# A fused layer on one core: the chunked linear attention computed on halves of 64 tokens, with its state in 32x32 blocks

## The chip, the cores and the metric

The kernel runs on one core of a Trainium2 chip. The metric is the device time of one execution in microseconds (us), as the median of several executions. The shorter one wins.

## What is computed

The reference is one layer on 1024 tokens of width 256, in float32:

```python
xn = _layernorm(x, axis=-1)
x = x + attention(xn) + ffn(xn)
```

The attention is a linear recurrence. Each of 16 heads of width 16 keeps a 16x16 state and walks over the tokens:

```python
S = S * b_t[..., None, None] + pk_t[..., :, None] * v_t[..., None, :]
z = z * b_t[..., None] + pk_t
numer = jnp.einsum('bhd,bhde->bhe', pq_t, S)
denom = jnp.sum(pq_t * z, axis=-1, keepdims=True) + EPS
```

`pq` and `pk` are `elu(rope(.)) + 1` of the queries and keys, `b_t` is a clipped sigmoid of a gate. The feed-forward part is a gated MLP of inner width 1024 (`silu(x @ gate_w) * (x @ up_w) @ down_w`) plus a product-key lookup that picks 8 of 512 experts per token.

## The kernel before

The program is written out per engine: one block each for TensorE, VectorE (DVE), ScalarE (ACT), GpSimd (POOL) and SyncE, and semaphores between them. Each engine runs its list strictly in order.

The front normalises the 8 groups of 128 tokens, transposes them into `xnT`, and makes the queries and keys of 3 chunks (`queries_keys`, L680) and the values and gates of all 8 (`v_and_z`, L672). Large weights are split into a high and a low part, and `product` (L639, matmul at L645) makes three passes of one-instruction matmuls of 512 columns. All other products are plain float32, which the profile shows as two matmul instructions each, with a weight load before each.

After the front comes a list written out by hand, `ORDER` (L49): 73 units of work, one letter and number each. `g`, `u` and `h` are gate, up and expert products (6 matmuls of 512 columns), `k` queries and keys, `r` and `t` routing, `p` transposes of expert probabilities, `d` the down products (L803), `o` the last products (L814, L817), which add the attention output and the experts. TensorE runs the units in this order. The other engines walk the same list (`for n, (kind, i) in enumerate(ORDER)`) and do what belongs to unit n; the table `AT` (L56) says at which n each of the smaller steps of routing, decay and weight splitting stands.

The attention is woven into the list by chunk c of 128 tokens. `Z_AT[c]` and `T_AT[c]` name the unit at which its steps start, each later step one unit further on:

- `denominators` (L718), `key_sums` (L1035), `query_dot` and `query_scale` (POOL), `query_weights` (L1044) make the scaled queries; `key_scale` scales the keys.
- Step 0: `head_transposes` (L733) puts queries and keys with heads on the partitions; ACT copies them out (`copy_heads`).
- Step 2: `scores` (L744) multiplies keys by queries, 8 matmuls that use 32 rows of the array, all 128 columns of it, and stream 256 columns (two masked copies of 128 queries). The four row blocks write four banks (3 to 6). Right behind it `chunk_update` (L763) multiplies keys by values with the whole array, 2 matmuls of 128 columns, into bank 7.
- Steps 2 and 3: `mask` (L1055) multiplies the scores of each bank (128x512) by the causal mask on VectorE, and `chunk_sum` (L1064) takes the update out of bank 7, multiplied by the block pattern and the decay.
- Step 4: `outputs` (L773) multiplies the state by the queries (2 whole-array matmuls of 128 columns) and adds the masked scores times the values: 16 matmuls that use all 128 rows and 32 columns of the array and stream 128 columns, into bank 6. ACT copies the result out (`copy_y`, L554).
- Step 5: `advance_state` (L1073) brings the 128x128 state of each half of the heads forward on VectorE.

A state is kept as a 128x128 matrix in which only the blocks of 16x16 on the diagonal are not zero.

## Time and profile before

| what | value |
|---|---|
| median of 3 runs (lowest to highest) | 191.18 us (191.06 to 192.11) |
| the profiled execution, its own time | 191.38 us |
| its span, from the first to the last instruction | 189.6 us |
| TensorE busy | 173.3 us (91%), 1144 matmuls |
| VectorE busy | 122.4 us (65%) |
| ScalarE busy | 70.8 us (37%) |
| GpSimd busy | 72.9 us (38%) |
| granted TensorE clock, mean | 1.000 |

Times in the profile are microseconds from the start of the span, durations of single instructions nanoseconds (ns) where marked as means. PE is TensorE's matmuls and PEld its weight loads. Matmuls are pipelined, so the duration of one is longer than the distance to the next; what a burst costs is read from the distance between starts. The chain of waits is the work followed back from the last instruction. L758 stands for line 758 of the kernel.

### The profile page before, as it was taken

The page shows a single profiled execution, that of the slowest core. Times are in us where ns is not written, and L with a number is a line of the kernel's source. Part 1 is how long each engine was busy: PE and PEld are TensorE (multiplying, and loading weights), DVE is VectorE, ACT ScalarE, POOL GpSimd, SP SyncE. Part 2 cuts the span into 40 slices and gives each one's busy share as a digit, 9 for nine tenths or more (in the row PEclk, how much of TensorE's full clock was granted, in tenths as well). Part 3 has the DMA queues.
Part 4 walks back from the last instruction along what each step waited for, and adds up shares of the span by engine and source line. Part 5 has one row for each costly group of instructions (what it writes and reads, how often), then busy time and mean ns, then how long its engine had stood idle before and what let it go on. Part 6 is the DMA issues. An engine that isn't in the chain of part 4 may idle for free.

```text
span 189.6 us, 3161 instructions
## 1 busy us (share of the span) xinstructions
PE 173.3 (91%) x1144; PEld 142.0 (75%) x1144; DVE 122.4 (65%) x310; ACT 70.8 (37%) x139; POOL 72.9 (38%) x88
## 2 busy tenths in 40 slices
PE   0297899999997999999999999999999999999993
PEld 0275788888865777798878878868877878999892
DVE  2798948499999999969497549455418246231130
ACT  2457597984174846601700091312231232000000
POOL 6013930746219444272494936906650200000000
PEclk9999999999999999999999999999999999999999
DMA  5999500000001020010010100000010000000101
GB/s 200 262 409 425 233 5 2 0 0 0 0 3 55 2 59 0 0 57 3 0 55 3 55 0 2 3 0 0 3 55 0 0 3 0 0 3 0 55 0 55
DMA packets 3758, 9.53 MB, mean 50 GB/s; under 512 B 448, under 2 KB 848, under 8 KB 3616
## 3 DMA queue, kind: packets, MB, share of 16 engines
q1 hardware_dynamic: 3456, 8.93, 12.5%
q0 software_dynamic: 144, 0.35, 1.1%
q8 instruction: 9, 0.15, 0.3%
q10 hardware_dynamic: 144, 0.07, 0.1%
q14 instruction: 5, 0.04, 0.1%
HBM read 8.29 MB, written 1.05 MB: 49 GB/s over the span
## 4 chain that ended last, share of the span: by engine, by line
PE 68%; DVE 12%; issue 7%; POOL 5%; ACT 4%; DMA 2%; POOLq 0%; DVEq 0%; ACTq 0%
PE bank L645 26%; PE bank L803 15%; PE bank L817 7%; PE bank L814 4%; PE bank L758 3%; PE bank L785 3%; POOL ropeA L367 2%; PE bank L769 2%; PE bank L794 2%; DVE tops L958 2%; DMA work<-x 2%; PE bank L741 2%; PE bank L780 2%; PE bank L653 1%; PE bank L728 1%
## 5 line engine op out<-in xcount | busy, mean ns | idle before, releaser
L803 PE MATMUL bank<-down,mid 128*128 128x256 f32 x128 | 28.6, 379 | 0.0
L803 PEld LDWEIGHTS bank<-down,mid 128*128 128x128 f32 x128 | 24.7, 196 | 2.3
L645 PE MATMUL bank<-early_p,xnT 128*128 128x512 f32 (+1 forms) x96 | 22.2, 376 | 4.1 <-DVE early_p L939 2.1
L645 PE MATMUL bank<-xnT,gate_p 128*128 128x512 f32 x96 | 25.7, 403 | 0.0
L645 PE MATMUL bank<-xnT,up_p 128*128 128x512 f32 x96 | 25.0, 399 | 0.0
L645 PEld LDWEIGHTS bank<-early_p,xnT 128*128 128x128 f32 x96 | 16.1, 203 | 8.0 <-DVE early_p L939 2.5
L1061 DVE TENSOR_TENSOR early<-bank,cst 128x512 f32<-128x512 f32 x32 | 20.4, 682 | 0.4 <-PE bank L758 0.4
L645 PEld LDWEIGHTS bank<-xnT,gate_p 128*128 128x128 f32 x96 | 17.4, 188 | 4.1 <-issue 0.4
L645 PEld LDWEIGHTS bank<-xnT,up_p 128*128 128x128 f32 x96 | 17.5, 189 | 3.8 <-issue 0.2
L1033 DVE TENSOR_TENSOR mid<-sil,bank 128x512 f32<-128x512 f32 x16 | 10.9, 678 | 13.9 <-ACT sil L542 9.2
L367 POOL TENSOR_TENSOR ropeA<-ropeA,phi 128x256 f32<-128x256 f32 x16 | 13.1, 847 | 13.9 <-DVE phi L902 13.8
L542 ACT ACTIVATE sil<-bank 128x512 f32<-128x512 f32 x16 | 9.6, 599 | 23.3 <-PE bank L645 16.0
L817 PE MATMUL bank<-ue,coef 128*128 128x256 f32 x64 | 15.1, 379 | 0.0
L562 ACT ACTIVATE yT<-bank 128x256 f32<-128x256 f32 x8 | 3.1, 384 | 32.0 <-PE bank L785 32.0
L381 POOL TENSOR_TENSOR qz<-phi,zt 128x256 f32<-128x256 f32 x8 | 7.0, 874 | 18.1 <-DVE zt L1041 18.0
L431 POOL TENSOR_TENSOR prob<-prob,yw 128x512 f32<-128x512 f32 x8 | 10.8, 1346 | 7.5 <-DVE prob L1023 7.5
L817 PEld LDWEIGHTS bank<-ue,coef 128*128 128x128 f32 x64 | 12.2, 190 | 1.6
L645 PE MATMUL bank<-xnT,deT 128*128 128x512 f32 x48 | 13.1, 408 | 0.0
L1095 DVE TENSOR_TENSOR phi<-bank,phi 128x256 f32<-128x256 f32 x8 | 3.4, 422 | 15.0 <-PE bank L803 15.0
L388 POOL TENSOR_TENSOR phi<-phi,qscale 128x256 f32<-128x256 f32 x8 | 5.0, 622 | 17.0 <-DVE qscale L1053 17.0
L1100 DVE TENSOR_TENSOR phi<-bank,phi 128x256 f32<-128x256 f32 x8 | 3.4, 424 | 11.8 <-PE bank L817 11.7
L645 PEld LDWEIGHTS bank<-xnT,deT 128*128 128x128 f32 x48 | 8.7, 188 | 1.8 <-issue 0.2
(136 smaller groups left out, 310.7 us busy)
## 6 DMA issues: line engine op xcount, KB each, us to landing
work<-x SPq DMA_DIRECT2D x4, 256.0 KB, 5.3
prob<-w_gu SPq DMA_DIRECT2D x2, 512.0 KB, 10.5
mid<-w_gu SPq DMA_DIRECT2D x2, 512.0 KB, 11.7
down<-w_down SPq DMA_DIRECT2D x1, 1024.0 KB, 14.1
phi<-x SPq DMA_DIRECT2D x4, 256.0 KB, 2.7
out<-phi SPq DMA_DIRECT2D x4, 256.0 KB, 2.0
early<-w_vr SPq DMA_DIRECT2D x1, 528.0 KB, 8.5
early<-w_qk SPq DMA_DIRECT2D x1, 512.0 KB, 3.9
```

Of the source, the lines that this page charges most:

```text
L367: g.tensor_tensor(a[:, :, s, :], a[:, :, s, :], b[:, :, 1 - s, :], ALU.add).then_inc(S["rot_ready"], 1)
L381: g.tensor_tensor(qz[:], phi[:, c, 0:HID], zt[:, c % 2], ALU.mult).then_inc(S["qz_ready"], 1)
L431: g.tensor_tensor(prob[:, b], prob[:, b], yw[:, q].unsqueeze(1).broadcast_to([P, NXI, NKEY]), ALU.mult).then_inc(S["prob1_ready"], 1)
L542: a.activation(sil[:, u % 2], place("gate", u)[:], ACT.Silu).then_inc(S["silu_ready"], 1)
L645: mm = t_.matmul(out_, lhs(a), rhs(b), start=i == 0, stop=i == n - 1)
L758: mm = t_.matmul(bank[3 + tile][:, u * 2 * P:(u + 1) * 2 * P], k_plain(c)[at, u, :], q_masked(c)[at, u, :, :].rearrange("p o n -> p (o n)" ...
L785: mm = t_.matmul(bank[6][TILE * tile:TILE * tile + TILE, u * P:(u + 1) * P], vpad[:, c, 4 * u + tile, o * D:o * D + TILE], sc[:, tile // 2 ...
L803: mm = t_.matmul(place("down", g)[:, 0:HID], mid[:, m, group_cols(g, HT)], down[:, m, :], start=m == 0, stop=m == MC - 1)
L814: t_.matmul(o, yT[:, k, group_cols(g, HT)], wo[:, k, :], start=k == 0, stop=False)
L817: mm = t_.matmul(o, coef[:, g % 2, e, :], ue[:, e, :], start=False, stop=e == EC - 1)
L1033: v.tensor_tensor(mid[:, u % MC, :], sil[:, u % 2], place("up", u)[:], ALU.mult).then_inc(S["mlp_ready"], 1)
L1061: v.tensor_tensor(sc[:, half, b, :].rearrange("p (i n) -> p i n", n=P), bank[3 + tile][:].rearrange("p (i n) -> p i n", n=P), con("causal" ...
```

## The change

Scores, masks and outputs are made on two halves (`s`) of 64 tokens. A score of a query in the second half with a key of the first half is no longer formed. Instead there is a state between the halves: the state at the chunk's start plus the first half's update. The state is kept as 32x32 blocks (a pair of heads each), twice per chunk and in two alternating copies.

- `scores`: 16 matmuls with 32 rows, 64 columns of the array and 128 streamed columns, where there were 8 with 32 rows, 128 columns and 256 streamed.
- `chunk_update`: 16 matmuls with 64 rows, 32 columns of the array and 32 streamed, where there were 2 of the whole array. It now runs for the last chunk too, for its first half only.
- `outputs`: 16 matmuls of state by queries with 32 rows, 32 columns and 64 streamed (8 in chunk 0), where there were 2 of the whole array; and 32 of values by scores with 64 rows, 32 columns and 64 streamed, where there were 16 with 128 rows and 128 streamed. The two halves go to banks 3 and 4.
- On VectorE a `mask` covers 256 columns where it covered 512; `mid_state` and `advance_state` are five instructions of 64 columns at step 3, in place of four of 128 at steps 2 and 5. `copy_y` is two copies.
- `ORDER` is a permutation of the same 73 units; `T_AT`, `Z_AT` and `AT` have new places; the lists of the front on VectorE, ScalarE and GpSimd are in a new order.

```diff
+SUBS = 2
+SUB = P // SUBS
...
-ORDER_TEXT = """h0 k3 r0 g0 r1 g1 t0 u0 u1 t1 h1 g2 g3 h2 h3 u2 g4 u3 k4 g5 u4 k5 u5 g6 u6 g7 u7 k6 d0 d1 d2 p0 o0 p1 k7 p2 o1
-o2 g8 p3 h4 d3 u8 u9 g9 h5 h6 h7 u10 g10 o3 u11 g11 g12 g13 g14 u12 u13 u14 g15 u15 p4 d4 o4 p5 p6 d5 d6 o5 o6 p7 d7 o7"""
+ORDER_TEXT = """r0 k3 t0 g0 r1 h0 t1 u0 g1 u1 g2 h1 g3 u2 h2 g4 k4 u3 u4 g5 u5 h3 g6 g7 k5 u6 u7 k6 d0 d1 d2 p0 g8 o0 p1 k7 o1
+p2 d3 p3 o2 g9 o3 u8 h4 g10 g11 u9 h5 u10 h6 h7 g12 u11 u12 g13 g14 g15 u13 u14 u15 p4 d4 p5 d5 o4 p6 d6 p7 o5 o6 d7 o7"""
...
-Z_AT = (11, 13, 22, 26, 33, 38, 45, 53)
-T_AT = (16, 20, 25, 29, 37, 42, 50, 56)
-MANY_BANKS = 14
-AT = dict(best0=5, best1=8, best_at0=10, best_at1=13, best_pairs=13, mark_pairs=15, indices=15, match_x=18, sums=20, rank_y=(18, 24, 25, 29), prob_mask=(30, 31, 32, 34, 39, 41, 46, 50), pair_sums=10, exponents=9, weigh=17, count_x=20, scale_xw=28, prob=(31, 32, 33, 37, 42, 45, 46, 52), bias=(19, 28, 39, 48), window=19, gate_decay=0, beta_T=4, scan=2, decay_T=6, dec=5, keep=2, scale0=5, scale1=5, gu2_hi=0, gu3_hi=2, gu2_lo=5, gu3_lo=4, feature3=7)
...
+Z_AT = (10, 12, 22, 26, 33, 40, 49, 55)
+T_AT = (16, 20, 25, 29, 37, 47, 51, 58)
+MANY_BANKS = 15
+AT = dict(best0=3, best1=9, best_at0=4, best_at1=9, best_pairs=9, mark_pairs=10, indices=12, match_x=20, sums=20, rank_y=(15, 25, 27, 29), prob_mask=(25, 29, 30, 34, 37, 38, 42, 43), pair_sums=5, exponents=5, weigh=15, count_x=22, scale_xw=29, prob=(29, 32, 33, 34, 38, 46, 47, 54), bias=(21, 28, 47, 49), window=18, gate_decay=1, beta_T=3, scan=2, decay_T=4, dec=3, keep=5, scale0=0, scale1=10, gu2_hi=1, gu3_hi=4, gu2_lo=11, gu3_lo=7, feature3=14)
...
-        state = sb("state", [P, HG, P])
+        state = sb("state", [P, 2, SUBS, HG, TILE])
...
-        sc = early[:, 0:2048].rearrange("p (s b n) -> p s b n", s=2, b=2)
+        sc = early[:, 0:2048].rearrange("p (s b n) -> p s b n", s=2, b=4)
...
+        upd = sb("upd", [P, SUBS, HG, TILE])
+        score_bank = bank[3:7]
+        update_at = (bank[7][:, 0:HG * TILE], bank[6][:, 2 * P:2 * P + HG * TILE])
+        output_at = tuple(bank[3 + s][:, 2 * P:3 * P] for s in range(SUBS))
...
             weights_hi()
+            rotate(0)
             split_weights(pool, g, 0)
-            rotate(0)
             rotate(1)
             rotate(2)
...
-                a.activation(yT[:, :, at:at + P], bank[6][:, 0:HID].rearrange("p (u n) -> p u n", u=HG), ACT.Copy).then_inc(S["yT_ready"], 1)
+                for s in range(SUBS):
+                    a.activation(yT[:, :, at + s * SUB:at + s * SUB + SUB], output_at[s].rearrange("p (u n) -> p u n", u=HG), ACT.Copy).then_inc(S["yT_ready"], 1)
...
@@ -572,31 +578,31 @@
             xnT_hi(0)
             xnT_hi(1)
             root(1)
+            root(2)
             normalise_even(1)
-            root(2)
             xnT_hi(2)
-            normalise_even(2)
             xnT_hi(3)
             root(3)
+            weights_hi(0)
+            normalise_even(2)
+            xnT_hi(4)
+            xnT_hi(5)
+            normalise_even(3)
             deT_hi()
-            xnT_hi(4)
-            normalise_even(3)
-            xnT_hi(5)
-            weights_hi(0)
             xnT_hi(6)
             xnT_hi(7)
+            features(0)
             copy_v(0)
-            features(0)
+            weights_hi(1)
             copy_v(1)
             copy_v(2)
+            features(1)
             copy_v(3)
             copy_v(4)
-            features(1)
-            weights_hi(1)
+            features(2)
             copy_v(5)
             copy_v(6)
             copy_v(7)
-            features(2)
...
-                    pe.wait_ge(S["yT_ready"], c)
+                    pe.wait_ge(S["yT_ready"], SUBS * c)
+                    pe.wait_ge(S["upd1_ready"], c)
...
                 for u in range(HG):
                     for tile in range(4):
                         at = slice(TILE * tile, TILE * tile + TILE)
-                        mm = t_.matmul(bank[3 + tile][:, u * 2 * P:(u + 1) * 2 * P], k_plain(c)[at, u, :],
-                                       q_masked(c)[at, u, :, :].rearrange("p o n -> p (o n)"), start=True, stop=True)
+                        for s in range(SUBS):
+                            own = slice(SUB * s, SUB * s + SUB)
+                            mm = t_.matmul(score_bank[tile][own, u * P:(u + 1) * P], k_plain(c)[at, u, own], q_masked(c)[at, u, :, own], start=True, stop=True)
                         if u == HG - 1:
                             mm.then_inc(S["s_done"], 1)
...
-                for hg in range(HG):
-                    mm = t_.matmul(bank[7][:, hg * P:(hg + 1) * P], phi[:, c, HID + hg * P:HID + (hg + 1) * P],
-                                   vpad[:, c, 4 * hg:4 * hg + 4, :].rearrange("p r (s d) -> p r s d", d=D)[:, :, 0:3:2, :], start=True, stop=True)
+                for u in range(HG):
+                    for tile in range(4):
+                        at = HID + u * P + TILE * tile
+                        for s in range(SUBS if c < NT - 1 else 1):
+                            own = slice(SUB * s, SUB * s + SUB)
+                            mm = t_.matmul(update_at[s][TILE * tile:TILE * tile + TILE, u * TILE:(u + 1) * TILE], phi[own, c, at:at + TILE],
+                                           vpad[own, c, 4 * u + tile, :].rearrange("p (s d) -> p s d", d=D)[:, 0:3:2, :], start=True, stop=True)
                 mm.then_inc(S["u_done"], 1)
...
                 pe.wait_ge(S["sc_ready"], 4 * c + 4)
+                pe.wait_ge(S["mid_ready"], c + 1)
+                pe.wait_ge(S["qp_ready"], c + 1)
                 if c >= 1:
-                    pe.wait_ge(S["state_ready"], 2 * c)
-                    pe.wait_ge(S["qp_ready"], c + 1)
+                    pe.wait_ge(S["state_ready"], c)
+                for s in range(SUBS):
+                    if c == 0 and s == 0:
+                        continue
                     for u in range(HG):
-                        t_.matmul(bank[6][:, u * P:(u + 1) * P], state[:, u, :], q_plain(c)[:, u, :], start=u == 0, stop=False, skip_group_check=True)
+                        for tile in range(4):
+                            at = slice(TILE * tile, TILE * tile + TILE)
+                            t_.matmul(output_at[s][at, u * SUB:(u + 1) * SUB], state[at, c % 2, s, u, :], q_plain(c)[at, u, SUB * s:SUB * s + SUB],
+                                      start=u == 0, stop=False, skip_group_check=True)
                 for u in range(HG):
                     for o in range(2):
                         for tile in range(4):
-                            at = (2 * u + o) * P
-                            mm = t_.matmul(bank[6][TILE * tile:TILE * tile + TILE, u * P:(u + 1) * P],
-                                           vpad[:, c, 4 * u + tile, o * D:o * D + TILE], sc[:, tile // 2, tile % 2, at:at + P],
-                                           start=c == 0 and u == 0 and o == 0, stop=u == HG - 1 and o == 1, skip_group_check=True)
+                            for s in range(SUBS):
+                                own = slice(SUB * s, SUB * s + SUB)
+                                at = (2 * u + o) * SUB
+                                mm = t_.matmul(output_at[s][TILE * tile:TILE * tile + TILE, u * SUB:(u + 1) * SUB],
+                                               vpad[own, c, 4 * u + tile, o * D:o * D + TILE], sc[own, c % 2, tile, at:at + SUB],
+                                               start=c == 0 and s == 0 and u == 0 and o == 0, stop=u == HG - 1 and o == 1, skip_group_check=True)
                 mm.then_inc(S["y_done"], 1)
...
-                            chunk_update(c)
+                        chunk_update(c)
...
                 v.reciprocal(qscale[:, c % 2], den[:]).then_inc(S["qscale_ready"], 1)
 
             def mask(c, half):
-                if half == 0 and c >= 1:
-                    dve.wait_ge(S["y_done"], c)
-                for b in range(2):
-                    tile = 2 * half + b
+                if half == 0 and c >= 2:
+                    dve.wait_ge(S["y_done"], c - 1)
+                for tile in (2 * half, 2 * half + 1):
+                    if tile == 3:
+                        dve.wait_ge(S["u_done"], c + 1)
                     dve.wait_ge(S["s_done"], 4 * c + tile + 1)
-                    v.tensor_tensor(sc[:, half, b, :].rearrange("p (i n) -> p i n", n=P), bank[3 + tile][:].rearrange("p (i n) -> p i n", n=P),
-                                    con("causal").unsqueeze(1).broadcast_to([P, 4, P]), ALU.mult).then_inc(S["sc_ready"], 1)
-
-            def chunk_sum(c):
+                    v.tensor_tensor(sc[:, c % 2, tile, :].rearrange("p (i n) -> p i n", n=SUB), score_bank[tile][:, 0:2 * P].rearrange("p (i n) -> p i n", n=SUB),
+                                    con("causal64").unsqueeze(1).broadcast_to([P, 4, SUB]), ALU.mult).then_inc(S["sc_ready"], 1)
...
+            def of_pair(s):
+                return update_at[s].rearrange("p (u n) -> p u n", n=TILE), con("pairblock").unsqueeze(1).broadcast_to([P, HG, TILE])
+
+            def mid_state(c):
 
                 dve.wait_ge(S["u_done"], c + 1)
-                if c >= 1:
-                    dve.wait_ge(S["state_ready"], 2 * c)
-                for hg in range(HG):
-                    v.scalar_tensor_tensor(upd[:, hg], bank[7][:, hg * P:(hg + 1) * P], enddec[:, hg, c:c + 1],
-                                           con("headblock"), ALU.mult, ALU.mult).then_inc(S["upd_ready"], 1)
+                if c >= 2:
+                    dve.wait_ge(S["y_done"], c - 1)
+                v.tensor_tensor(upd[:, 0], *of_pair(0), ALU.mult).then_inc(S["upd0_ready"], 1)
+                dve.wait_ge(S["upd0_ready"], c + 1)
+                if c == 0:
+                    v.tensor_copy(state[:, 0, 1], upd[:, 0]).then_inc(S["mid_ready"], 1)
+                else:
+                    dve.wait_ge(S["state_ready"], c)
+                    v.tensor_tensor(state[:, c % 2, 1], state[:, c % 2, 0], upd[:, 0], ALU.add).then_inc(S["mid_ready"], 1)
 
             def advance_state(c):
 
-                if c >= 1:
-                    dve.wait_ge(S["y_done"], c + 1)
-                for hg in range(HG):
-                    dve.wait_ge(S["upd_ready"], 2 * c + hg + 1)
-                    if c == 0:
-                        v.tensor_copy(state[:, hg], upd[:, hg]).then_inc(S["state_ready"], 1)
-                    else:
-                        v.scalar_tensor_tensor(state[:, hg], state[:, hg], enddec[:, hg, c:c + 1], upd[:, hg], ALU.mult, ALU.add).then_inc(S["state_ready"], 1)
+                v.tensor_tensor(upd[:, 1], *of_pair(1), ALU.mult).then_inc(S["upd1_ready"], 1)
+                dve.wait_ge(S["upd1_ready"], c + 1)
+                dve.wait_ge(S["mid_ready"], c + 1)
+                v.tensor_tensor(upd[:, 1], state[:, c % 2, 1], upd[:, 1], ALU.add).then_inc(S["whole_ready"], 1)
+                dve.wait_ge(S["whole_ready"], c + 1)
+                v.tensor_tensor(state[:, (c + 1) % 2, 0], upd[:, 1], enddec[:, :, c:c + 1].broadcast_to([P, HG, TILE]), ALU.mult).then_inc(S["state_ready"], 1)
...
@@ -1111,36 +1137,36 @@
             scales(0)
             normalise(0)
             normalise(1)
+            moments(1)
             xnT_lo(0)
             xnT_lo(1)
+            variances(1)
             early_lo()
-            moments(1)
-            variances(1)
             moments(2)
             scales(1)
             variances(2)
             normalise(3)
             scales(2)
             moments(3)
+            vr_lo()
+            xnT_lo(2)
             variances(3)
-            xnT_lo(2)
+            normalise(5)
             xnT_lo(3)
-            normalise(5)
+            rope(0)
             scales(3)
+            xnT_lo(4)
             normalise(7)
-            vr_lo()
-            xnT_lo(4)
             xnT_lo(5)
             xnT_lo(6)
             xnT_lo(7)
-            rope(0)
             rope(1)
             rope(2)
+            feature(0)
+            feature(1)
+            split_weights(dve, v, 1)
+            feature(2)
             embed_lo()
-            feature(0)
-            split_weights(dve, v, 1)
-            feature(1)
-            feature(2)
...
-                    if step == 5 and c < NT - 1:
-                        advance_state(c)
+                    if step == 3:
+                        mid_state(c)
+                        if c < NT - 1:
+                            advance_state(c)
...
-                        if c < NT - 1:
-                            chunk_sum(c)
...
-    put("headblock", p[:, None] // D == p[None, :] // D)
+    put("causal64", p[:, None] % SUB <= np.arange(SUB)[None])
+    put("pairblock", p[:, None] % TILE // D == np.arange(TILE)[None] // D)
```

## Rows read from the trace of the kernel before

**Rows 1.** The page: busy time of the engines, and the span in 40 slices.
```profile
PE 173.3 (91%) x1144; PEld 142.0 (75%) x1144; DVE 122.4 (65%) x310; ACT 70.8 (37%) x139; POOL 72.9 (38%) x88
...
PE   0297899999997999999999999999999999999993
...
DVE  2798948499999999969497549455418246231130
...
PEclk9999999999999999999999999999999999999999
```
**Rows 2.** The waits of TensorE: us in total, times, longest.
```profile
PE bank L653 <- DVE xn L1107: 6.1, 1, 6.1
PE bank L645 <- DVE early_p L939: 2.1, 1, 2.1
PE bank L785 <- DVE early L1061: 1.4, 1, 1.4
```
**Rows 3.** The chain of waits in order of time, chunk 4's stretch: start, us, what.
```profile
111.71 1.07 PE bank L758 x16
112.79 0.64 PE bank L769 x4
113.43 1.38 PE bank L645 x6
...
118.26 0.44 PE bank L780 x4
118.70 1.01 PE bank L785 x32
119.72 1.59 PE bank L645 x6
```
**Rows 4.** Timelines of TensorE up to 111.70, 111.93, 118.735 and 118.80 us.
```profile
111.64 0.50 PE L758 MATMUL bank<-ring 32*128 32x256 f32 x4
...
111.64 0.71 PE L758 MATMUL bank<-ring 32*128 32x256 f32 x8
...
118.63 0.32 PE L785 MATMUL bank<-early,vpad 128*32 128x128 f32 x4
...
118.63 0.43 PE L785 MATMUL bank<-early,vpad 128*32 128x128 f32 x8
```
**Rows 5.** Line 785 by itself: durations in ns, shortest, median, longest.
```profile
L785 PE MATMUL bank<-early,vpad x256: 272/273/297, 61.1 to 160.3; 128*32 128x128 f32 x128
```
**Rows 6.** Groups of instructions by shape: busy us, mean ns, idle before.
```profile
L1082 DVE SCALAR_TENSOR_TENSOR state<-state,enddec,upd 128x128 f32<-128x128 f32 x12 | 5.9, 534 | 5.3 <-PE bank L785 5.3
...
L902 DVE TENSOR_TENSOR ropeA<-bank,recur 128x512 f32<-128x512 f32 x8 | 5.5, 684 | 0.9 <-PE bank L645 0.9
...
L1095 DVE TENSOR_TENSOR phi<-bank,phi 128x256 f32<-128x256 f32 x8 | 3.4, 422 | 15.0 <-PE bank L803 15.0
...
L975 DVE TENSOR_TENSOR yi<-yi,cst 128x64 f32<-128x64 f32 x1 | 0.2, 226 | 0.0
```
**Rows 7.** Timeline of VectorE, ahead of chunk 0's outputs.
```profile
53.83 0.69 DVE L985 TENSOR_TENSOR xmatch<-xi,cst 128x512 bf16<-128x512 f32 x1
...
58.02 1.28 DVE L1061 TENSOR_TENSOR early<-bank,cst 128x512 f32<-128x512 f32 x2
59.22 0.60 DVE L1070 SCALAR_TENSOR_TENSOR upd<-bank,enddec,cst 128x128 f32<-128x128 f32 x2
59.73 1.28 DVE L1061 TENSOR_TENSOR early<-bank,cst 128x512 f32<-128x512 f32 x2
```
**Rows 8.** Timeline of TensorE and ScalarE in the front.
```profile
18.79 1.75 PE L645 MATMUL bank<-early_p,xnT 128*128 128x272 f32 x12 [1.04 <-DVE xnT L890]
...
22.01 1.28 ACT L536 ACT_TABLE_LOAD   x1
...
24.33 1.91 PE L645 MATMUL bank<-early_p,xnT 128*128 128x272 f32 x13 [0.27 <-ACT yrank L522]
...
16.29 1.05 ACT L526 ACTIVATE gate_p<-prob 128x1024 fp32r<-128x1024 f32 x1
```

More of the change, by code:

```diff
@@ L88 @@
 BANK_OF, WAS_IN, LAST_EARLY = bank_table()
-BANK7 = [what for n in range(len(ORDER)) for what in [("Z", c) for c in range(NT) if Z_AT[c] == n] + [("U", c) for c in range(NT - 1) if T_AT[c] + 2 == n]]
+BANK7 = [what for n in range(len(ORDER)) for what in [("Z", c) for c in range(NT) if Z_AT[c] == n] + [("U", c) for c in range(NT) if T_AT[c] + 2 == n]]
 CONST_PARTS = [("ident", P), ("xno", NXI * TOPK), ("chunkcol", NT), ("parity", 2), ("key32", NKEY), ("rank1", TOPK), ("causal", P),
-               ("headblock", P), ("cos", NT * D), ("sin", NT * D), ("headrows", HG * P)]
+               ("causal64", SUB), ("pairblock", TILE), ("cos", NT * D), ("sin", NT * D), ("headrows", HG * P)]
 def const_columns():
@@ L241, in build @@
             beyond1_ready xw_ready prob0_ready prob1_ready prob2_ready prob_ready zc_done zt_ready qz_ready densum_ready den_ready
-            qscale_ready qs_ready tr_done k_ready qp_ready qm_ready s_done sc_ready u_done upd_ready state_ready y_done yT_ready
+            qscale_ready qs_ready tr_done k_ready qp_ready qm_ready s_done sc_ready u_done upd0_ready upd1_ready mid_ready whole_ready state_ready y_done yT_ready
             gate_done up_done silu_ready mlp_ready h_done h_ready pT_done coef_ready d_done fa_ready fin_done xb_ready fin_ready
@@ L303, in wait_bank7_free @@
             else:
-                eng.wait_ge(S["upd_ready"], 2 * c + 2)
+                eng.wait_ge(S["upd0_ready"], c + 1)
         def gate_up(w, part):
```

6 lines of the change are left out of this document (2 added, 4 removed).

## The prediction

> **What bounds the kernel now.** I read the page's first two parts, then TensorE's waits, then the chain of waits in order of time, and last the timelines of single bursts. TensorE is busy for 173.3 of 189.6 us, at 9 tenths or nearly so in every slice behind the front, and the granted clock is full throughout, the 2.4 GHz level and not the 1.2 [rows 1]. Its waits are few: 6.1 and 2.1 us in the front, where nothing can be multiplied yet, and behind it one of 1.4 us that the profile names, for the masks of chunk 0 [rows 2]. So from about 24 us on the sum of TensorE's bursts sets the end. VectorE is at 9 from slice 8 to slice 16 (38 to 80 us) and is looser later [rows 1]: it can hold TensorE up in the middle, and nothing else can for long.
>
> The profiled execution took 191.38 us, 1.8 more than its span and 0.2 more than the median. The sum is made against 191.38, and 0.2 comes off at the end. About 0.5%, 1 us, is what a measurement of this kernel can tell from no change.
>
> **What a chunk costs on TensorE before.** Chunk 4 has no stall in it. In the chain: scores 1.07, update 0.64, state 0.44, values by scores 1.01, and the unit behind them 1.59 where such a unit otherwise takes 1.38, so 0.21 more [rows 3]. That is 3.37 us.
>
> The bursts are made of waves, one matmul in each of four array blocks. In the scores, 4 have started in a stretch that ends 0.50 behind the first start and 8 in one of 0.71 [rows 4]: a wave of 256 streamed columns takes 0.21. For 128 columns it is 0.43 less 0.32, 0.11 (0.109 from the whole-array state products, 0.44 for 4 [rows 3]). I take 0.213 and 0.109, so 0.054 for 64 columns and 0.027 for 32. Within a wave the four start close together: 0.32 for all four, of which one takes at most 0.297 [rows 4, 5], so about 7 ns apart.
>
> What is left over is the price of changing the shape of the blocks. Scores: 1.07 less 4 x 0.213 is 0.22 on the way in (with 128 weight columns to load). Update: 0.64 less 0.44 is 0.20 back to the whole array. Values by scores: 1.01 less 8 x 0.109 is 0.14 on the way in (32 weight columns), and 0.21 on the way out [rows 3].
>
> **What it costs after.** Eight blocks now run beside each other in scores, update and values by scores, four in the state products. A wave of eight takes the longer of its streaming and of 8 starts at 7 ns, 0.056.
> - Scores: 32 instructions, 4 waves of 128 columns, 0.44, and 0.17 on the way in, between 0.14 and 0.22.
> - Update: 32 instructions, 4 waves bound by starts, 0.22, and 0.14 in; 0.21 out to the whole array.
> - State: 32 instructions on four blocks, 8 waves of 64 columns, 0.43, and 0.14 in.
> - Values by scores: 64 instructions, 8 waves of eight, 0.45, and 0.14 in, 0.21 out.
>
> The sum is 2.55 us: the streaming falls by 1.06 (2.60 to 1.54), and two more changes of shape give 0.24 back. A chunk saves 0.82, six chunks 4.9. Chunk 0 had no state product and now has half of one: 0.82 - 0.44 + 0.22 = 0.60. Chunk 7 had no update and now has half: 0.82 - 0.43 + 0.11 = 0.50. Together **6.0 us off TensorE's path**. Nothing in the trace runs eight blocks at once, so this is bounded: by no gain at all where blocks go four at a time (worked out below), and by 7.1 where the two added changes of shape cost half of 0.14 each.
>
> **VectorE and ScalarE.** A mask falls from 512 columns to 256. A product of 512 columns from a bank takes 684 ns, one of 256 takes 422 [rows 6]. Two masks in a row take 1.28 [rows 7], so they start 0.60 apart, 0.08 less than one lasts; at 256 columns that makes 0.34, and four masks save 1.0 a chunk. The four state instructions (two sums 0.60 in a row [rows 7], two of 534 ns [rows 6]) become five of 64 columns at 226 ns and a semaphore each, about 1.2 for 1.5. ScalarE has one copy more per chunk. Off the path all of it, except where masks are late: chunk 0's four masks and the sum ran from 58.02 to 61.01 [rows 7], and TensorE waited through the last 1.4 of that [rows 2]. The comparison of 0.69 that stood before them, at 53.83 [rows 7], moves behind, to unit 20, and the masks need 1.0 less; the five state steps now stand among them, 1.2 where the sum took 0.6, and give 0.6 back. So about 1.1 of the 1.4 goes, and I count **1.0 off**. Between none and 1.5. What is late next is the chain of query scaling of chunks 1 and 2, which the change doesn't touch.
>
> New waits: `outputs` also waits for the middle state, but that stands ahead of the last two masks on VectorE, so it is never the later one. Mask 3 waits for the update, which follows the scores at once (0.36 us), hidden by three masks. `scores` waits for two copies of the output instead of one, at least two units after it was made. SyncE's reloads of x wait for `u_done`, which comes no later relative to its chunk; GpSimd's four bias adds stand at units 21, 28, 47 and 49 (19, 28, 39, 48 before), at least two units ahead of the down product that they are added to.
>
> **The front.** On ScalarE the copy of the first weight block (1.05 [rows 8]) moves ahead of the second normalisation, and on VectorE `scales(3)` moves behind `rope(0)` (two of 684 ns [rows 6]). The last transposes come about 1.3 later, and the first value product starts near 20.1, not 18.79. But before, the later value products waited for ScalarE anyway, which loaded a table for 1.28 and copied after it, and they started at 24.33 [rows 8]. With the new lists these copies end in time for product 5 to 7 at about the same 24 to 26 us, so the front ends near 26.7 in both. In `ORDER`, `rope(3)` now stands ahead of `scan_decay` on VectorE, and the decay transpose of unit 4 waits for some 0.4. I count **0.4 on**, between 0.5 off and 1.5 on. The other moved units are the same work; the last two, d7 and o7, stay last.
>
> Sum: 191.38 - 6.0 - 1.0 + 0.4 = 184.8, less 0.2 for the median: **184.6 us**.
>
> **Rivals.**
> - *Four blocks at a time.* The trace shows four row blocks together (scores) or four column blocks together (values), never both. If eight run as two groups of four, scores cost 0.43 more and values by scores 0.42, the update nothing, as it is bound by starts. That is 6.8 over 8 chunks: 191.4, no change. Against it speaks only that rows and columns each work alone. 9%.
> - *State blocks take turns, the other side.* The four state blocks lie on the diagonal: four different row blocks that write one bank. Before, row blocks that ran together wrote four different banks, and what shared a bank (values by scores) had all rows. If row blocks cannot share a bank, 32 instructions go one after another at 0.054: 1.73 for 0.43, 1.3 more in 7.5 chunks, 9.8 in all: 194.4, slower. It decides from a burst of the state above 1.2 us. For it: nothing here shows the case. Against it: the four write different partitions, as the values did, which do run together. 8%. The Trainium skill speaks for this rival, in TensorEngine Tiling (Array Packing), Restrictions and Gotchas: different row tiles cannot access the same bank at the same time. No row of this kernel shows it either way.
> - *A slower sustained start.* Starts 7 ns apart are seen in fours only; over a whole burst the pace is one per 27 ns (32 in 0.87). If that were a bound of starting and not of streaming, the 160 instructions of a chunk took 4.3 us in place of 1.54, 2.8 more and about 206 us in all. That the same pace times two fits the 256-column waves (0.213 for four) speaks for streaming. 4%. The Trainium skill, in TensorE: Matmul & The Clock Gate, Wait — 56ns, not 53.3ns?, gives starts never closer than about 25 ns however few the columns; the 7 ns between different blocks in this trace disagree, so it can hold only for one block.
> - *The new order stalls.* TensorE's list is in order, and chunks 5 to 7 move back by 5, 1 and 2 units. Two waits like the one of chunk 0 (1.4) and a front at its upper bound (1.1 more) give 4 more: 188.5. Against it: the masks have fewer columns, and VectorE has slack from 90 us on. 17%.
>
> **How the numbers follow.** The forecast itself, 182 to 187, has 62%. It and the order rival end faster, except for a tail of the latter: faster 0.78. The four-block rival and that tail are no change: 0.10. The state and start rivals are slower: 0.12. The range goes from 182.0 (7.1 off TensorE's path, the 1.5 and the front's 0.5) up to 189.5, past the order rival and half of a four-block loss; left out are the rest of that, 194.4 and above, about 2 in 10.
>
> **What would show it.** In the profile after: scores near 0.6 in the chain and 8 starts within 0.06; update with its exit near 0.57; state 0.57; values 0.59 and 0.21 more behind. State near 1.8 means the bank rival, scores near 1.0 the four-block one, starts 25 ns apart the third. TensorE's wait for L1061's successor at chunk 0 should be gone, masks near 0.34 apart, and the unit behind the front should start at 26 to 28 us. I am wrong if TensorE's waits behind the front grow past 3 us, or if the sum per chunk stays above 3.

## The result, and the profile after

The changed kernel takes **183.62 us** (median of 4 runs, 183.41 to 184.31), beside 191.61 for the kernel before on the same chip: ratio 0.959, 95% interval 0.955 to 0.963. The forecast was 184.6, in a range of 182.0 to 189.5. The profiled execution took 183.69 us with a span of 181.5. The time came out near the forecast, but three of its terms are off, and that it is so near is in part luck: their errors cancel.

The page of the changed kernel, beside [rows 1]:

```profile
PE 166.9 (92%) x1952; PEld 138.3 (76%) x1952; DVE 119.4 (66%) x319; ACT 71.4 (39%) x147; POOL 75.9 (42%) x88
...
DVE  1799869999999989899796886311808236212210
...
PEclk9999999999999999999999999999999999999999
```

TensorE has 6.4 us less work in 808 more instructions, and the granted clock is full throughout. VectorE is at 8 or 9 from slice 6 to slice 18 (27 to 86 us), longer than before. The waits of TensorE, beside [rows 2]:

```profile
PE bank L659 <- DVE xn L1133: 6.0, 1, 6.0
PE bank L651 <- DVE early_p L959: 2.7, 1, 2.7
PE bank L651 <- DVE xnT L910: 1.3, 1, 1.3
PE bank L798 <- DVE early L1082: 1.1, 1, 1.1
```

The first three belong to the front. The fourth is the wait for chunk 0's masks: it was 1.4, nearly all of it was to go, and 1.1 is still there. The chain of waits through a chunk without a stall, beside [rows 3] (start, us, what):

```profile
133.60 2.76 PE bank L651 x12
136.36 0.62 PE bank L767 x32
136.99 0.41 PE bank L781 x25
137.39 2.96 PE bank L651 x12
...
141.22 0.58 PE bank L798 x32
141.80 0.79 PE bank L806 x53
142.59 4.32 PE bank L651 x18
```

Scores 0.62, update 0.41, state 0.58, values by scores 0.79. Twelve products take 2.76 behind another unit, as in the first of these lines, so 18 take 4.14, and the exits are 0.20 and 0.18. The sum is 2.78 us for the chunk, beside 3.37 before and 2.55 forecast.

From the starts of TensorE's instructions I split the span of each trace into four parts: the start of the first unit behind the front; the bursts (what scores, update, state and values take, with what the unit behind them takes over its usual time); everything else at its usual pace, which I set at 129.65 for every kernel, and 3.3 of tail; and what is left over, waiting. Waiting is thus a remainder, good to about half a microsecond: the changed kernel has 0.8 of it, though the wait for chunk 0's masks alone is 1.1. So rows are to be compared with one another, and 0.0 does not mean that nothing waits. A wait counts here by the starts that it delays, so the many of 0.2 to 0.5 us are in it, which the view of waits leaves out or shows shorter. In us:

| kernel | first unit | bursts | waiting behind it | span |
|---|---|---|---|---|
| before | 26.7 | 26.0 | 4.0 | 189.6 |
| after | 26.1 | 21.7 | 0.8 | 181.5 |
| old order, new blocks | 27.1 | 21.8 | 8.3 | 190.1 |
| new order, old blocks | 26.1 | 25.7 | 0.0 | 184.7 |
| old lists in the front | 27.9 | 21.7 | 1.6 | 184.1 |
| all state steps late | 26.8 | 21.6 | 2.0 | 183.3 |
| advance late, first run | 26.1 | 21.6 | 0.2 | 180.8 |
| old order, new blocks, advance late | 26.8 | 21.6 | 4.2 | 185.6 |
| halves of heads swapped | 27.1 | 21.7 | 0.8 | 182.5 |
| outputs by halves of heads | 26.1 | 22.6 | 0.7 | 182.2 |
| after, again | 26.1 | 21.7 | 0.8 | 181.5 |
| advance late, again | 26.4 | 21.5 | 0.2 | 181.0 |
| bias add later | 26.4 | 21.7 | 0.1 | 181.1 |
| ranking later | 26.6 | 21.7 | 0.2 | 181.4 |

So the 8.0 us of span are about 4.3 of bursts, 3.1 of waiting and 0.7 of front. A check that needs no usual pace is the time in which TensorE is idle behind the front: 2.9 us before, 1.1 after, 6.5 with the old order and the new blocks, 0.3 with the new order and the old blocks. It leaves out the part of a wait in which earlier matmuls still run, and it has the same sequence.

One more term lies outside the span. The time of an execution less its span is 1.81 us in both traces with the old blocks and 2.14 to 2.17 in all twelve with the new ones. So the blocks cost some 0.35 us there; what it is, no trace shows.

### The profile page after: what moved, and what is told of

The parts are those of the page before. It is cut to its first block, busy times and chain, and to the rows that moved or that the text cites. A ratio compares the mean times of both kernels' runs of the same rounds, so it can differ in the third digit from the quotient of the medians.

```text
span 181.5 us, 4825 instructions
## 1 busy us (share of the span) xinstructions
PE 166.9 (92%) x1952; PEld 138.3 (76%) x1952; DVE 119.4 (66%) x319; ACT 71.4 (39%) x147; POOL 75.9 (42%) x88
## 4 chain that ended last, share of the span: by engine, by line
PE 85%; DVE 8%; DMA 3%; ACT 1%; issue 1%; SPq 0%; ACTq 0%
PE bank L651 38%; PE bank L824 15%; PE bank L838 8%; PE bank L835 4%; PE bank L806 3%; DMA work<-x 3%; PE bank L798 2%; PE bank L767 2%; PE bank L815 2%; PE bank L747 2%; PE bank L734 2%; PE bank L736 2%; PE bank L781 1%; DVE xnT L910 1%; DVE stats L890 1%; PE bank L675 1%
## 5 line engine op out<-in xcount | busy, mean ns | idle before, releaser
L651 PE MATMUL bank<-xnT,gate_p 128*128 128x512 f32 x96 | 25.1, 400 | 0.0
L651 PE MATMUL bank<-early_p,xnT 128*128 128x512 f32 (+1 forms) x96 | 21.3, 372 | 4.0 <-DVE early_p L959 2.7
L386 POOL TENSOR_TENSOR qz<-phi,zt 128x256 f32<-128x256 f32 x8 | 7.5, 940 | 22.5 <-DVE zt L1061 22.5
L568 ACT ACTIVATE yT<-bank 128x128 f32<-128x128 f32 x16 | 3.5, 273 | 26.0 <-PE bank L806 26.0
L1082 DVE TENSOR_TENSOR early<-bank,cst 128x256 f32<-128x256 f32 x32 | 11.9, 414 | 0.4 <-PE bank L767 0.4
L393 POOL TENSOR_TENSOR phi<-phi,qscale 128x256 f32<-128x256 f32 x8 | 6.1, 767 | 13.1 <-DVE qscale L1073 12.9
L379 POOL TENSOR_TENSOR phi<-phi,rdec 128x256 f32<-128x256 f32 x8 | 6.8, 844 | 11.4 <-DVE rdec L953 11.4
L1121 DVE TENSOR_TENSOR phi<-bank,phi 128x256 f32<-128x256 f32 x8 | 3.4, 420 | 12.2 <-PE bank L824 12.2
```

What stands on the lines that cost most here:

```text
L379: g.tensor_tensor(kk, kk, rdec[:, t].unsqueeze(2).broadcast_to([P, HEADS, D]), ALU.mult).then_inc(S["kp_ready"], 1)
L386: g.tensor_tensor(qz[:], phi[:, c, 0:HID], zt[:, c % 2], ALU.mult).then_inc(S["qz_ready"], 1)
L393: g.tensor_tensor(qq, qq, qscale[:, c % 2].unsqueeze(2).broadcast_to([P, HEADS, D]), ALU.mult).then_inc(S["qs_ready"], 1)
L651: mm = t_.matmul(out_, lhs(a), rhs(b), start=i == 0, stop=i == n - 1)
L1082: v.tensor_tensor(sc[:, c % 2, tile, :].rearrange("p (i n) -> p i n", n=SUB), score_bank[tile][:, 0:2 * P].rearrange("p (i n) -> p i n", n ...
```

## The experiments

**Blocks and order apart.** One kernel has the new blocks on the old order (`ORDER`, `Z_AT`, `T_AT`, `AT`, `LAG` and the lists of the front as before), the other the old blocks on the new order. The two entries of `LAG` that differ are read nowhere. The first edit in part, from the changed kernel:

```diff
-T_AT = (16, 20, 25, 29, 37, 47, 51, 58)
+T_AT = (16, 20, 25, 29, 37, 42, 50, 56)
...
```

> The blocks of 64 tokens with the old order of units, old places and old front. If TensorE's bursts are the gain (main theory): the bursts take 5.5 us less as in the changed kernel (0.62, 0.41, 0.58, 0.79 and 0.2 per chunk), waits are about those of the kernel before, so 185 to 187 us. If the new order is the gain (rival): 189 us or more.

> The new order, places and front with the old whole-chunk scores, masks, state and outputs. Main theory: worth 2.5 us at most, 189 to 192 us, since the old masks (0.60 apart instead of 0.34) arrive later at the same places. Rival, the order is the gain: 185 to 187 us.

The new order with the old blocks took 186.43 us against 191.38, ratio 0.974 (0.972 to 0.975): 5.0 us from the order alone, of which some 4.0 is waiting and 0.7 the front. The wait for chunk 0's masks is gone there, and one wait is left behind the front that the view lists:

```profile
PE bank L728 <- POOL phi L374: 0.3, 1, 0.3
```

In the kernel before the view lists four such waits beside the 1.4 of [rows 2], 1.2 us together, among them:

```profile
PE bank L758 <- issue: 0.4, 1, 0.4
PE bank L741 <- POOL phi L388: 0.3, 1, 0.3
...
PE bank L769 <- DVE zt L1041: 0.3, 1, 0.3
```

The order here is the list of units, the places of the steps and the lists of the front together; apart from the front, which of them removes the waiting was not tried.

The new blocks on the old order took 192.81, ratio 1.008 (1.006 to 1.011): slower than the kernel before, where the main theory expected 185 to 187, although its bursts are as short as those of the changed kernel. What they saved came back as waiting, which rose from 4.0 to 8.3 us. Its waits of TensorE:

```profile
PE bank L798 <- DVE early L1082: 3.9, 2, 2.1
...
PE bank L781 <- DVE zt L1061: 1.2, 2, 0.9
```

And a stretch of it by windows (from:to, us, busy time and instructions of PE, PEld, DVE, ACT and POOL, then the granted clock, DMA):

```profile
100.00:102.00 2.00, 0.58 (x33) 0.49 (x33) 2.00 (x6) 0.00 (x0) 0.48 (x2) 1.00 0.00 0
102.00:103.00 1.00, 1.00 (x71) 0.83 (x65) 0.89 (x2) 0.00 (x0) 0.63 (x1) 0.73 0.00 0
103.00:106.00 3.00, 3.00 (x10) 2.31 (x9) 0.04 (x1) 0.45 (x2) 0.48 (x1) 0.52 0.02 5
106.00:109.00 3.00, 3.00 (x17) 2.71 (x16) 2.84 (x6) 0.00 (x0) 1.68 (x3) 1.00 0.00 0
```

Before the clock fell, TensorE waited 1.8 us for masks (0.58 busy in two us) and ran the bursts of small blocks; then the granted clock was 0.52, near the 1.2 GHz level, for some 3 us, in which the starts of six products of 512 columns lay 0.43 apart and not 0.23: 6 x 0.2, 1.2 us, are a cost behind that wait. The mean granted clock of this execution, of 192.19 us, is 0.991; the other three of this kernel, 192.44 to 193.26 us, have 0.982, so the clock fell in all four, and for longer in three.

The bursts get short by the blocks whatever the order: 21.8 and 21.7. The waiting depends on both: the blocks add 4.3 us of it on the old order and 0.8 on the new. So the two edits do not simply add up. On the old order the blocks cost 1.4 us, on the new one they are worth 2.8 (186.43 to 183.62).

**The lists of the front.** The changed kernel with the lists of VectorE, ScalarE and GpSimd ahead of the first unit as before (on VectorE, among others, `rope(0)` goes back behind `scales(3)` and the transposes' last copy, `xnT_lo(7)`).

> The changed kernel with the old lists of the front on VectorE, ScalarE and GpSimd. If the front's 0.7 us (first unit at 26.06 instead of 26.72) goes straight to the end: 184.3 us. If the wait for chunk 0's masks takes it up: 183.6, and that wait shrinks by 0.7. If the prediction's addition was right (new front later by 0.4 somewhere): 183.2 or less.

It took 185.49, ratio 0.969 (0.967 to 0.971), more than any of the three expectations gave. The front of the changed kernel by the timeline of TensorE:

```profile
19.89 6.34 PE L651 MATMUL bank<-early_p,xnT 128*128 128x272 f32 x48 [1.30 <-DVE xnT L910]
```

and of the kernel with the old lists (in an execution of 186.22 us, 0.7 above the median):

```profile
19.96 1.74 PE L651 MATMUL bank<-early_p,xnT 128*128 128x272 f32 x12 [1.04 <-DVE xnT L910]
22.25 1.01 PE L651 MATMUL bank<-early_p,xnT 128*128 128x272 f32 x6 [0.56 <-DVE phi L922]
23.45 1.77 PE L651 MATMUL bank<-early_p,xnT 128*128 128x272 f32 x12 [0.19 <-DVE phi L922]
25.51 2.51 PE L651 MATMUL bank<-early_p,xnT 128*128 128x272 f32 x18 [0.29 <-ACT yrank L527]
27.86 1.55 PE L651 MATMUL bank<-xnT,early_p 128*128 128x512 f32 x6
```

With the new lists the 48 value products run through; with the old ones they stop three times, twice for VectorE and once for ScalarE. The first unit then starts at 27.9. The ten traces with the new lists have 26.05 to 27.06 with the same list, and the three with the old lists on the old order 26.7 to 27.1. So a difference under 1 us in the front is not read from one trace. On the new order the new lists are worth 1.9 us in time (183.62 to 185.49); that the changed kernel's front ends before that of the kernel before is not certain.

**When the state steps run on VectorE.** One kernel moves all five state steps of a chunk behind its last masks, the next only the three that advance the state (`advance_state`), and a third does the latter on the old order. The edit of the last two:

```diff
 for c, step in t_steps(n):
     if step == 3:
         mid_state(c)
-        if c < NT - 1:
-            advance_state(c)
...
 for c, step in t_steps(n):
     if step == 3:
         mask(c, 1)
+        if c < NT - 1:
+            advance_state(c)
```

> The changed kernel with the five state steps of VectorE behind the last two masks instead of ahead of them. If those steps are what keeps chunk 0's outputs waiting (1.2 us): the middle state then comes last, 1.2 us after the masks at most, the wait falls to 0.3 or none, 182.4 to 183.0 us. If VectorE is simply behind there (rival): the wait stays within 0.3 and the time at 183.4 to 183.8.

> The changed kernel with the three steps of the next chunk's state behind the last two masks; the two of the middle state stay ahead of them. Theory: the state steps ahead of the masks, not VectorE's lateness as a whole, make chunk 0's outputs wait, and the new waits of the kernel with all five moved came from bank 7 being freed late, which the first of the five does. Then the 1.1 us wait of chunk 0 goes, no wait of bank 7 comes, and it is 0.9 to 1.2 us faster than the changed kernel, 182.4 to 182.9. Rival: VectorE passes the delay on to the next user of it, and the time stays at 183.4 to 183.9.

> The old order with the new blocks, and the three steps of the next state behind the masks. If the place of the state steps makes most of the waits that the blocks brought to the old order (8.3 us lost behind the front, 4.0 in the kernel before): lost falls to 4 to 6 us, 188.5 to 190.5 in all. If the old order's places are too tight for the blocks whatever VectorE does first: 192 to 193.

Ahead of chunk 0's outputs VectorE's timeline of the changed kernel shows what takes the time:

```profile
54.87 0.74 DVE L1082 TENSOR_TENSOR early<-bank,cst 128x256 f32<-128x256 f32 x2
55.53 0.21 DVE L1093 TENSOR_TENSOR upd<-bank,cst 128x64 f32<-128x64 f32 x1
55.78 0.97 DVE L1096 COPY state<-upd 128x64 f32<-128x64 f32 x1
56.67 0.21 DVE L1103 TENSOR_TENSOR upd<-bank,cst 128x64 f32<-128x64 f32 x1
56.92 0.55 DVE L1106 TENSOR_TENSOR upd<-state,upd 128x64 f32<-128x64 f32 x1
57.50 0.65 DVE L1108 TENSOR_TENSOR state<-upd,enddec 128x64 f32<-128x64 f32 x1
58.07 0.74 DVE L1082 TENSOR_TENSOR early<-bank,cst 128x256 f32<-128x256 f32 x2
```

The masks are 0.33 apart, as forecast, but the five steps take 2.5 us (55.53 to 58.07), not 1.2. The two that read a bank take 0.21 each; the three that read SBUF alone take 0.97, 0.55 and 0.65. GpSimd works without a pause beside them. The copy ends at 56.75, just behind the GpSimd add that began before it and ended at 56.70:

```profile
55.40 1.30 POOL L420 TENSOR_TENSOR pair<-pair,xn 128x512 f32<-128x512 f32 x1
```

In the eleven other traces with the new blocks this add runs beside this copy too: the copy takes between 0.29 and 0.97 and always ends 0.05 behind the add.

With all five behind, the wait at chunk 0 goes, but two others come, and it is slower than the changed kernel: 184.73, ratio 0.965 (0.963 to 0.967).

```profile
PE bank L734 <- DVE upd L1093: 1.8, 2, 1.4
```

The bank of the update is read late, and the denominators of a later chunk need it. With only the three behind, 183.35, ratio 0.957 (0.954 to 0.959), near what the rival expected, and no wait for chunk 0, but one of 0.5 at chunk 1's update:

```profile
PE bank L781 <- DVE zt L1061: 0.5, 1, 0.5
```

On the old order the same edit gains far more, and more than was expected: 187.8, ratio 0.980 (0.977 to 0.984), where the blocks alone had 1.008, and the clock fell in none of its executions. So half of the 8.3 us of waiting, the clock's part included, hung on three steps of VectorE standing ahead of two masks; 4.2 are left there.

**Why the values by scores took 0.79.** Within that burst the narrow timelines of TensorE in the changed kernel, up to 141.78, 141.97, 142.10 and 142.37 us (start, us, and how many had started):

```profile
141.73 0.29 PE L806 MATMUL bank<-early,vpad 64*32 64x64 f32 x8
...
141.73 0.46 PE L806 MATMUL bank<-early,vpad 64*32 64x64 f32 x32
...
141.73 0.60 PE L806 MATMUL bank<-early,vpad 64*32 64x64 f32 x37
...
141.73 0.86 PE L806 MATMUL bank<-early,vpad 64*32 64x64 f32 x64
```

8 have started by 0.05 us and 32 by 0.24, four waves of 0.06, as forecast; the next 0.13 see only five more, and the last start comes at 142.37, 0.64 behind the first. All eight bursts of the kernel have these 0.24 and 0.64, chunk 0's too, ahead of which only half of the state products stand. Two runs ask why: with the halves of heads in the other order, and with state and values done by halves of heads, 16 and 32 instructions twice.

```diff
-                for u in range(HG):
+                for u in (1, 0):
...
```

```diff
-                for s in range(SUBS):
-                    if c == 0 and s == 0:
-                        continue
-                    for u in range(HG):
+                for u in range(HG):
+                    for s in range(SUBS):
+                        if c == 0 and s == 0:
+                            continue
...
-                for u in range(HG):
```

> The values-by-scores products with the two halves of the heads in the other order. In the changed kernel the first 32 of the 64 starts of a burst keep the pace of 0.056 per wave of eight, the rest take 0.40 instead of 0.22. If TensorE's queue of decoded work runs dry there (theory): the same first 32 are fast and the rest slow, whichever half of the heads they are. If it is something about the operands of the second half (rival): the slow part comes first.

> State and values-by-scores products by halves of the heads: 16 state, 32 value, 16 state, 32 value instructions, two changes of shape more per chunk. If a burst slows behind 32 starts (theory): each value part of 32 starts takes about 0.24 and 0.48 in all, down from 0.64, and with 0.28 for the changes of shape the kernel is about 1 us slower, 184.5. If the second half of the value products is slow for another cause: 0.24 and 0.40, and the kernel 2 us slower, 185.8.

With the order swapped (184.66 us, one run) the burst looks the same, up to 142.94 and 143.07:

```profile
142.70 0.46 PE L806 MATMUL bank<-early,vpad 64*32 64x64 f32 x32
...
142.70 0.60 PE L806 MATMUL bank<-early,vpad 64*32 64x64 f32 x37
```

With halves (184.4, one run) each 32 start in 0.24 and none is slow, but two more changes of shape stand between:

```profile
141.64 0.42 PE L798 MATMUL bank<-ring,state 32*32 32x64 f32 x16
142.00 0.46 PE L805 MATMUL bank<-early,vpad 64*32 64x64 f32 x32
142.38 0.42 PE L798 MATMUL bank<-ring,state 32*32 32x64 f32 x16
142.74 0.46 PE L805 MATMUL bank<-early,vpad 64*32 64x64 f32 x32
```

All sixteen parts of that run take 0.24. So the slow part goes by the count in one burst and not by its operands. The bursts come to 22.60 in place of 21.69: 0.91 more, while 8 x 0.17 are saved (0.64 less 2 x 0.24), so 16 changes of shape cost 2.25, 0.14 each, the price taken in the prediction.

What the count stands for is argued, not shown. The Trainium skill, in TensorE: Matmul & The Clock Gate, Architectural detail: the array is 16× 32×32, not 1× 128×128, gives TensorE a queue of 64 instructions; 32 products with their 32 weight loads are 64, and the trace breaks just behind them. No run here varied the loads against the products, so a limit on how fast work of this kind is supplied would look the same.

**The rest of the wait.** The kernel with the three steps behind the masks was run again beside the changed one, and two further edits follow the wait on. In the first, GpSimd's second bias add moves from unit 21 to 23, away from the matching of keys (L1005).

```diff
-bias=(21, 28, 47, 49)
+bias=(23, 28, 47, 49)
```

> The changed kernel once more, so that the next two stand beside it on one chip: both theories expect 183.4 to 184.0 us.

> The changed kernel with the three advance steps of the state behind the last masks of a chunk. Theory (these steps delay the masks of chunk 0, for which TensorE waits 1.1 us, and the wait that comes instead at chunk 1's update is 0.56): 0.5 to 1.0 us below the changed kernel timed beside it. Rival (the two waits are the same delay of VectorE in another place): no difference beyond the interval.

> As the run with the advance steps behind the masks, and GpSimd's bias add of one tile moved to a later chunk, away from VectorE's matching of keys. Theory (a VectorE step with both inputs in SBUF is stretched while GpSimd runs its add, 1.69 us instead of 0.69, and this delays chunk 1's update): the matching step returns to about 0.7 to 1.0 us, the 0.56 us wait at chunk 1's update goes, and the time is 182.5 to 183.0, some 0.5 below the run before it. Rival (the step is long for a reason of its own): it stays near 1.7 us, the wait stays, and the time is that of the run before it.

They took 183.59, 183.19 and 183.24: ratios 0.958 (0.956 to 0.960), 0.957 (0.955 to 0.959) and 0.956 (0.954 to 0.958). The gain of 0.5 or more was not there; what there is can't be told from none. Yet the step did what it was to do. VectorE in the second run:

```profile
58.96 1.79 DVE L1005 TENSOR_TENSOR xmatch<-xi,cst 128x512 bf16<-128x512 f32 x1
```

GpSimd beside it there:

```profile
58.92 1.28 POOL L447 TENSOR_TENSOR phi<-phi,bo_sb 128x512 f32<-128x512 f32 x1
```

and VectorE with the add moved:

```profile
58.94 0.68 DVE L1005 TENSOR_TENSOR xmatch<-xi,cst 128x512 bf16<-128x512 f32 x1
```

One step is 1.1 us shorter, and the wait of 0.5 at chunk 1's update is gone. But TensorE, now earlier, waits at the denominators of chunk 3:

```profile
PE bank L734 <- POOL phi L379: 0.6, 1, 0.6
```

and these start at 72.82, as they do in the run without the move (72.78). The last run goes after that: VectorE's second ranking step, which stood right behind the rope of chunk 3 while GpSimd worked on the same chunk, moves from unit 25 to 27, and the third from 27 to 28.

```diff
-rank_y=(15, 25, 27, 29)
+rank_y=(15, 27, 28, 29)
```

> As the run with the bias add moved, and VectorE's second ranking step, which has both inputs in SBUF and stands right behind the rope of chunk 3, moved two units later. Theory (GpSimd's rope and decay steps of chunk 3, 2.33 and 1.10 us there instead of 1.41 and 0.62 elsewhere, are stretched by that ranking step, and their end at 72.8 us is what TensorE's denominators wait for in all three kernels of the last call, whatever was saved before): the two steps return to about 1.4 and 0.6, the wait of 0.75 at 72 us goes, and the time is 182.4 to 182.9, some 0.5 below the run before it. Rival (those steps are long for another reason, or the next step of VectorE takes the gain): the denominators still start near 72.8 or the units behind them wait as much, and the time stays at 183.2.

GpSimd's two steps with the bias add moved:

```profile
69.38 2.33 POOL L372 TENSOR_TENSOR ropeA<-ropeA,phi 128x256 f32<-128x256 f32 x2 [0.52 <-DVE phi L922]
71.67 1.10 POOL L379 TENSOR_TENSOR phi<-phi,rdec 128x256 f32<-128x256 f32 x1
```

and with the ranking moved as well:

```profile
69.56 1.79 POOL L372 TENSOR_TENSOR ropeA<-ropeA,phi 128x256 f32<-128x256 f32 x2 [0.52 <-DVE phi L922]
71.31 0.62 POOL L379 TENSOR_TENSOR phi<-phi,rdec 128x256 f32<-128x256 f32 x1
```

The denominators start at 72.26, their wait is gone, and the time is 183.32, ratio 0.957 (0.955 to 0.958): no gain. The ranking steps now stand between the two pairs of masks of chunk 3, and TensorE waits there instead:

```profile
PE bank L798 <- DVE early L1082: 0.4, 1, 0.4
```

Both theories of this run are half right: GpSimd's steps were stretched beside VectorE's, and the next step of VectorE took the gain. The decay step of 1.10, though, stood beside VectorE's product for the expert weights (L1043, both inputs in SBUF, 71.61 to 72.28) and not beside the ranking, which had only pushed that product there. Up to some 84 us VectorE has little time to spare, and a wait taken from one place turned up in another three times running. No version here beats the changed kernel by what can be measured.

## Why the prediction was right, and where its steps failed

- **The bursts.** Right in kind, 4.3 us and not 6.0. Eight blocks do run together, and that is the mechanism that was forecast. Scores were forecast at 0.61 and took 0.62, the state 0.57 and took 0.58, the exits 0.21 and took 0.20 and 0.18. The step that failed is "Values by scores: 64 instructions, 8 waves of eight, 0.45, and 0.14 in": 0.79 in place of 0.59, since the waves hold only for 32 starts. The update was 0.05 low as well. A chunk without a stall took 2.78 and not 2.55, which is 1.8 in eight, and 6.0 less 4.3 is 1.7.
- **Four blocks at a time, blocks in turn on one bank, starts 25 ns apart.** All three are refuted by the burst: 8 starts within 0.05 us, and the state products, four diagonal blocks on one bank, at 0.58 and not 1.73. On the second, the Trainium skill, in TensorEngine Tiling (Array Packing), Restrictions and Gotchas, says that different row tiles cannot access the same PSUM bank simultaneously. This does not hold for these blocks, which differ in their columns too: 32 of them take 0.44 (0.58 less the 0.14 of the way in), eight waves of 0.056.
- **Chunk 0's masks, "1.0 off".** The masks fell as forecast and the wait stayed at 1.1, for 1.4. The step that failed is "the five state steps now stand among them, 1.2 where the sum took 0.6": they took 2.5. The price of 226 ns came from an instruction with GpSimd at rest; here GpSimd was adding beside them. That the five steps held the masks up is shown by moving three of them behind, which takes the wait away; the time did not follow, since other waits came.
- **The new order.** This is the largest miss: it was costed as "the same work", and by itself it is worth 5.0 us, of which some 4.0 is waiting. Behind the front only the wait of 1.4 had been counted as there to be won; the rest lay in small ones of 0.2 to 0.5 (chunk 0's scores, chunk 1's update, the transposes, the denominators), for which [rows 2] has no line. "Behind it one of 1.4 us that the profile names" was read too narrowly: the view names four more, 1.2 us together.
- **The rival "the new order stalls"** is turned round: it is the old order that stalls with the new blocks, by 8.3 us, enough to make the blocks slower without the new order.
- **The front, "0.4 on".** The first value product came at 19.89, near the 20.1 forecast. The step that failed is "the later value products waited for ScalarE anyway": with the old lists two of the three stops are VectorE's, in the kernel before as well (0.6 and 0.2 us against ScalarE's 0.3); with the new lists all three are gone, so that the front ends no later, and in this trace 0.7 earlier. How much of the 0.7 is the run's is open. The wait of 0.4 for the decay did not come.
- **The sum.** 1.7 too much from the bursts, 2.1 too little from waiting, 1.1 too little from the front: 1.5 us in all, less 0.4 because the time around the span was 2.2 (183.69 less 181.5) and not 1.8, a cost of the blocks that the sum left out. The profiled execution was 1.1 below the sum. That the forecast came so near is luck in so far as these errors cancel; that the bursts get shorter, and by most of what was said, is not.

## What to carry to other kernels

Add up the small waits before calling an order good: the starts of the bound engine, each against its usual distance, show what a list of the longest waits leaves out. A shorter burst pays only if what it waits for comes earlier by as much; test the edit and the order that comes with it separately and together, since here the blocks lose on the old order and win on the new. Price a VectorE step with two inputs in SBUF by a row of the same stretch, with GpSimd as busy as it will be.

## What the runs showed of the hardware

- Eight blocks of 64 rows and 32 columns start within 0.05 us and go on in waves of 0.06 for 64 columns, for 32 starts, which take 0.24 from the first to the last; the other 32 take 0.40. Four diagonal blocks of 32x32 on one bank start together too, in waves of 0.056.
- VectorE's steps with two inputs in SBUF, and a copy within SBUF, are stretched beside GpSimd's: a comparison of 512 elements took 0.68 with GpSimd at rest and 1.1 to 1.8 beside its steps; the copy of 64 elements took 0.29 to 0.97 in the twelve traces that have it, and ended 0.05 behind GpSimd's add in each. The steps that read a bank took 0.21 beside the same adds, and a reduction with one input in SBUF (L1010, all five state steps late) took 0.67 beside one. It goes both ways: GpSimd's decay step took 1.10 beside VectorE's product with two inputs in SBUF and 0.62 beside one that reads a bank. The Trainium skill, in SBUF — State Buffer, Who interferes with whom, has the two engines share one pair of ports, held for a whole instruction, and with this the runs agree: the comparison of 1.79 ends 0.55 behind the add of 1.28 that stood beside it (60.75 and 60.20), not far from the 0.68 that it takes alone.
- The granted clock fell in the trace of the old order with the new blocks, after a wait of 1.8 us with bursts of small blocks behind it (0.58 us busy of 2.00), to near the 1.2 GHz level for some 3 us. It did not fall in the changed kernel after a wait of 1.1 with the same bursts, nor in the old order with the three steps late, where a stretch of 2.00 us had 0.59 busy.
